# Layer 2 of a four-layer graph network: values in pairs of quarters, and some transposed tiles copied by one engine

**Profiler page.** The page is one execution under the profiler, slowest core; times in us unless marked ns, Lnnn a source line. Parts: engine busy times, 40 slices in busy tenths (PEclk is TensorE's granted clock), DMA queues, the critical chain, the costliest instruction groups (busy, mean ns, idle before and its releaser), DMA issues.

```text
span 284.4 us, 5279 instructions; the slowest of 8 cores (281.7 to 284.4 us)
## 1 busy us (share of the span) xinstructions
PE 249.5 (88%) x2005; PEld 136.0 (48%) x2005; DVE 238.7 (84%) x437; ACT 211.1 (74%) x314; POOL 175.2 (62%) x119
## 2 busy tenths in 40 slices
PE   3979689899897989989999999999997398689885
PEld 3442122223134678946767777777764122122323
DVE  4567998998998588697998999999857999999953
ACT  3355767678768599876799899888844999889911
POOL 4017187597644500119999999999400679988940
PEclk9999999999999799999999999999999869897999
DMA  6899000000000020002440000000000000000002
GB/s 120 246 331 303 9 0 3 0 2 0 0 2 2 0 76 0 0 3 74 148 148 3 2 2 0 2 2 0 5 2 0 0 2 0 0 2 0 0 0 76
DMA packets 3912, 11.15 MB, mean 39 GB/s; under 512 B 688, under 2 KB 944, under 8 KB 3888
## 3 DMA queue, kind: packets, MB, share of 16 engines
q1 hardware_dynamic: 3600, 10.16, 11.6%
q10 hardware_dynamic: 288, 0.66, 0.9%
HBM read 10.29 MB, written 0.52 MB: 38 GB/s over the span
## 4 chain that ended last, share of the span: by engine, by line
PE 62%; DVE 20%; ACT 7%; DMA 6%; issue 4%; SPq 0%; DVEq 0%; ACTq 0%
PE psum L537 11%; PE acc L964 8%; PE acc L670 7%; PE acc L810 6%; PE psum L788 6%; DMA edge<-in_adjT 4%; DVE ring L1781 3%; PE psum L773 3%; PE psum L646 3%; PE acc L773 3%; PE acc L957 2%; ACT ring L1067 2%; PE psum L654 2%; DVE ring L1427 2%; DVE tiles L1781 1%
## 5 line engine op out<-in xcount | busy, mean ns | idle before, releaser
L523 POOL TENSOR_TENSOR tiles<-tiles,edge 128x1024 f32<-128x1024 f32 x20 | 46.9, 2379 | 21.6 <-ACT tiles L1244 21.6
L1067 ACT ACTIVATE ring<-psum 128x1024 f32<-128x1024 f32 x32 | 31.1, 1021 | 17.3 <-PE psum L654 17.3
L1630 DVE CUSTOM_DVE_ANT_0 ring<-psum,maskB 128x1024 f32<-128x1024 f32 x32 | 39.0, 1217 | 0.0
L487 POOL TENSOR_SCALAR maskB<-v 128x1024 bf16<-128x1024 int32 x8 | 28.9, 3637 | 15.1 <-DVE hn L1335 8.1
L1155 ACT ACTIVATE ring<-ring,small 128x1024 f32<-128x1024 f32 x32 | 36.7, 1145 | 0.2 <-DVE small L1630 0.2
L964 PE MATMUL acc<-tiles,v 128*32 128x512 f32 x128 | 32.8, 659 | 1.6 <-POOL tiles L523 1.6
L537 PE MATMUL psum<-ident,ring 128*128 128x128 f32 x256 | 33.6, 274 | 0.0
L472 POOL TENSOR_TENSOR xs<-xs,tC 128x512 f32<-128x512 f32 x13 | 20.3, 1563 | 21.0 <-DVE tC L1437 21.0
L537 PEld LDWEIGHTS psum<-ident,ring 128*128 128x128 f32 x256 | 29.4, 141 | 5.6 <-issue 1.9
L1781 DVE SCALAR_TENSOR_TENSOR ring<-psum,vn,edge 128x1024 f32<-128x1024 f32 x24 | 29.0, 1277 | 0.4 <-PE acc L918 0.4
L1427 DVE TENSOR_SCALAR ring<-ring 128x1024 f32<-128x1024 f32 x26 | 23.4, 905 | 4.4 <-ACT ring L1067 4.0
(11 more groups left out here) (295 smaller groups left out, 658.4 us busy)
## 6 DMA issues: line engine op xcount, KB each, us to landing
edge<-in_adjT SPq DMA_DIRECT2D x8, 512.0 KB, 12.8
v<-in_adj SPq DMA_DIRECT2D x8, 512.0 KB, 3.3
rows<-in_rows ACTq DMA_DIRECT2D x1, 640.0 KB, 8.4
xin<-in_x SPq DMA_DIRECT2D x2, 256.0 KB, 3.7
out<-xs SPq DMA_DIRECT2D x2, 256.0 KB, 2.2
wT<-in_matrices SPq DMA_DIRECT2D x1, 320.0 KB, 14.2
wT<-in_matrices SPq DMA_DIRECT2D x1, 256.0 KB, 5.0
w<-in_L_gnn_W SPq DMA_DIRECT2D x2, 64.0 KB, 13.8
```

The lines of the kernel that those rows point to most:

```text
L487: pool.tensor_scalar(maskB[:, c, :], adj_stage[:, c % 2, :].bitcast(I32), 0.0, -BIG, ALU.is_equal, ALU.mult).then_inc(S["maskN_ready"], 1)
L523: pool.tensor_tensor(tile, tile, edge[:, n % T, :], ALU.mult).then_inc(S["p3_pool"], 1)
L1067: go(ring[:, u % RING, :], slot[slot0(u)], ACT.Exp, scale=SCALE).then_inc(S["e0_done"], 1)
L1630: v.tensor_tensor_reduce(out=ring[:, w % RING, :], in0=slot[1 - w % 2], in1=maskB[:, w // H0, :], scale=-SCALE, scalar=-FLOOR, op0=ALU.add ...
```

**Timings so far.**

| what | before |
|---|---|
| time, median of 3 runs | 286.58 us (286.13 to 288.6) |
| profiled execution: its own time / span of its slowest core | 286.25 us / 284.4 us |
| busy over the span: PE, DVE, ACT, POOL | 88%, 84%, 74%, 62% |
| busy in 170 to 180 us, in the loop of layer 2: PE, DVE, ACT, POOL | 10.00, 9.24, 8.85, 9.77 us of 10 |
| granted TensorE clock in that stretch | 1.00 |
| chain that ended last: PE, DVE, ACT, DMA | 62%, 20%, 7%, 6% |

**Task.**

```python
q = (x @ wq.T + bq).reshape(b, n, H, HD).transpose(0, 2, 1, 3)   # n = 1024, H = 4, HD = 32
k, v = ...
scores = jnp.einsum('bhnd,bhmd->bhnm', q, k) / jnp.sqrt(jnp.float32(HD))
scores = jnp.where(adj[None, None] == 0, -jnp.inf, scores)
attn = jnp.nan_to_num(jax.nn.softmax(scores, axis=-1), nan=0.0)
out = jnp.einsum('bhnm,bhmd->bhnd', attn, v)
out = out.transpose(0, 2, 1, 3).reshape(b, n, D_OUT)
return out @ wo.T + bo
```

**Modification.** The loop takes two quarters of the values in every second unit, in the place of one in every unit. Units 2, 6, 10, ..., 26 are copied whole by ScalarE; VectorE skips them, and the waits are counted accordingly.

```diff
+COPIED_WHOLE = range(2, UNITS2 - 4, H0)
...
+        def wait_even(eng, units):
+            eng.wait_ge(S["t2_even"], units - len([u for u in COPIED_WHOLE if u < units]))
...
                 def transposed(w):
                     pe.wait_ge(S["p2_ready"], w + 1)
-                    for i, copied in enumerate(("t2_even", "t2_odd")):
+                    for i in range(2):
                         if 0 < w < UNITS2 - 2:
-                            pe.wait_ge(S[copied], w)
+                            if i == 0:
+                                wait_even(pe, w)
+                            if i == 1 or w - 1 in COPIED_WHOLE:
+                                pe.wait_ge(S["t2_odd"], w)
                         transpose_half(transposed_at(w), ring[:, w % RING, :], i).then_inc(S["t2_psum"], 1)
...
                         pe.wait_ge(S["v_ready"], 3)
-                        pe.wait_ge(S["t2_even"], H0 * (blk + 1))
+                        wait_even(pe, H0 * (blk + 1))
                         pe.wait_ge(S["t2_odd"], H0 * (blk + 1))
...
-                    if w >= VALUES_LAG + H0:
-                        values((w - VALUES_LAG) // H0 - 1, (w - VALUES_LAG) % H0)
+                    if w >= VALUES_LAG + H0 and (w - VALUES_LAG) % 2:
+                        for part in ((w - VALUES_LAG) % H0 - 1, (w - VALUES_LAG) % H0):
+                            values((w - VALUES_LAG) // H0 - 1, part)
...
                 transposed(UNITS2 - 1)
+                values(T - 2, H0 - 2)
                 values(T - 2, H0 - 1)
...
-                    go(pT[w % PT_RING][:, HALF:N], transposed_at(w)[:, HALF:N], ACT.Copy).then_inc(S["t2_odd"], 1)
+                    cs = slice(0 if w in COPIED_WHOLE else HALF, N)
+                    go(pT[w % PT_RING][:, cs], transposed_at(w)[:, cs], ACT.Copy).then_inc(S["t2_odd"], 1)
...
-                    if w >= COPY_LAG:
+                    if w >= COPY_LAG and w - COPY_LAG not in COPIED_WHOLE:
                         copy_even(w - COPY_LAG)
```

**Predicted.** TensorE was taken to bound layer 2's loop. Pairs save about 4.6 us, whole copies give it back, and up to 1 us lost at edge operations is offset at start and end: 286.2 us, between 282.6 and 289.0 us.

**Outcome.** Run time went up by 1.6%.

| | before | after |
|---|---|---|
| time, median of 4 runs | 287.54 us (286.13 to 288.6) | 292.36 us (291.18 to 293.29) |
| ratio, 95% interval | | 1.0158 (1.0106 to 1.0209) |
| profiled execution: its own time / span of its slowest core | 286.25 / 284.4 us | 293.29 / 291.4 us |

The account below looks back on a forecast made before the run.

Parts of the forecast that it names:

- What the pairs save: Layer 2's loop, on TensorE: joining two quarters saves 0.33 us a pair, 0.66 us a group, about 4.6 us in all.
- The stall of 0.65 us a group: Layer 2's loop: TensorE waits for ScalarE's whole copy, 1.02 + 0.10 - 0.47 = 0.65 us in each group.
- "-0.66 + 0.65, about zero": Each group of four units: the pairs' saving of 0.66 us against the whole copy's stall of 0.65 us.
- the first units and the joined quarters at the end: Start and end of layer 2's loop: gain about as much as edge operations lose, up to 1 us.
- the forecast's 1 us: Four groups with a ScalarE edge operation: its next half copy perhaps 0.3 us late, up to 1 us lost.
- The rival: Layer 2's loop: whole copy hides behind existing waits, up to 4.6 us stay, 282.0 us; faster by over 1% had 0.22.

**Why the prediction was wrong.**

The forecast was no change, 286.2 us between 282.6 and 289.0 us; the measured time is 292.36 us, 1.6% slower. The main cause: ScalarE's copy of a whole transposed tile stands between two sets of transposes that share the one PSUM tile, in just the units that pairing has left with nothing but 0.47 us of scores to hide it. In each group of four units (from one small transpose to the next) 1.19 us go by from the end of the one set to the start of the other, so TensorE, busy without a gap before, stands idle for 0.72 us, and the transposes behind such a wait take 0.17 to 0.19 us more. The loop, measured from VectorE's third row maximum of the 32 to its last, takes 65.0 us and not 61.2 us.

- **What the pairs save was right: 0.33 us a pair, 0.66 us in a group of four units.** In the trace after, two quarters take 1.01 us and the scores of every unit 0.47 us. With the pairs alone a group takes 8.43 us against 8.74 us before, as 0.34 us are given back for another reason, told below.
- **The stall of 0.65 us a group was close but short.** It was put together of a copy of 1.02 us, 0.10 us for two hand-overs and the 0.47 us of scores in parallel. The copy took 1.03 us, the hand-overs 0.02 us and 0.14 us: 1.19 - 0.47 = 0.72 us.
- **The step that failed is the sum "-0.66 + 0.65, about zero", which left out what the transposes cost behind a wait.** Eight transposes took 0.87 us where their weights are loaded ahead of time, and 1.03 to 1.07 us where they wait for a copy first; the first load then starts behind the wait. This comes twice in a group, behind the whole copy and in the other unit with no values behind the last. With it the sum is -0.66 + 0.72 + 0.19 + 0.17 = +0.42 us, and the group grew from 8.75 us to 9.17 us; the five groups between the first and the sixth small transpose lost 2.3 us (46.03 against 43.73 us, on core 0). The Trainium skill, "TensorE: Matmul & The Clock Gate", section "Part 2: What happens when you issue a matmul", says that weight loads are pulled ahead of running matmuls. The trace agrees where no wait stands between: the first load began 0.40 us ahead of the transposes, and only 0.03 to 0.06 us ahead behind a wait. The trace before had this price in it: the chain of waits there has eight transposes at 1.02 or 1.03 us wherever their loads begin late, as in the first units and behind a quarter with no scores between (0.07 us ahead in both):

```profile
142.74 1.03 PE psum L537 x8
...
200.31 1.02 PE psum L537 x8
```

- **That the first units and the joined quarters at the end would gain up to 1 us failed outright.** The start of the loop, from the third row maximum to the first small transpose, went from 15.34 to 16.89 us; with the 2.3 us of the groups that makes the 3.8 us of the loop. The pairs alone cost 0.25 us of it and the whole copies alone 0.69 us. The traces show where the 1.55 us go, as two whole copies fall in the start. The first, of unit 2, has ScalarE in the chain of waits: the transposes of unit 5 end 11.13 us after the third row maximum, and 11.14 us with the whole copies alone, against 10.61 us before and 10.60 us with the pairs alone. From there on the change takes 1.03 us more than before, the pairs alone 0.27 us and the whole copies alone 0.16 us: the second copy, of unit 6, has the same 1.19 us with only scores to fill it as those of the groups. The sixth and last group, which has joined quarters too, went from 7.24 to 7.29 us.
- **The edge operations on ScalarE (1.14 to 1.24 us each, on the edge weights, between its units) mattered less in the groups than the forecast's 1 us:** the three groups with one took 9.20 to 9.30 us, 0.03 to 0.13 us over the others. The fourth lies in the start, in the chain of waits; it lies there with the pairs alone too, which lost 0.25 us.
- **The rival, that the copy would hide behind waits that the loop has anyway, found no such waits in the groups.** TensorE had none there before. In the first units VectorE was busy for 9.96 us of 10 before, with a row maximum every 1.74 us, and the scores waited for it; the whole copy did not hide there either, but cost some 0.53 us (11.13 against 10.60 us above).

The runs show the cause as a clash of the two parts. The loop took 61.2 us before; with the pairs alone it took 60.3 us (kernel 0.9966 of before, 0.9922 to 1.0010), with the whole copies alone 62.6 us (1.0038, 1.0000 to 1.0076). Together they would come to -0.9 + 1.4 = +0.5 us, and took 65.0 us, +3.8 us. With the same pairs and as many whole copies, moved one unit to where a pair of quarters follows, it took 60.7 us (0.9995, 0.9937 to 1.0053). With ScalarE still copying the whole tile but signalling each half by itself, it took 63.0 us (1.0092, 1.0060 to 1.0124). So in the groups neither pairing nor ScalarE's extra work is the loss; where the copy falls is. The start of the loop keeps 0.66 us of loss with the copies moved, 0.25 us with no whole copy. The relief of VectorE (9.29 us busy of 10 before, 8.37 us after, part of which is the slower loop) bought nothing that shows: with the whole copies alone, which relieve it as much, the loop was 1.4 us longer.

The 3.8 us of the loop are 1.3% of the time, inside the interval of 1.1% to 2.1%; whether the little that is over has a cause of its own, the runs can't tell.

**What to carry to other kernels.**

When work is gathered to save switches, look at what its old, even spread was hiding: each small piece may have been the cover of a hand-over (the copy of a result by one engine before the next may write) on a buffer that has no second copy. For every wait on such a buffer, compare the hand-over (copy plus both signals) with the work that stands in its gap, unit by unit and not on average, and add what the engine pays to start behind a wait. If one engine is to copy more, put the long copy where the long work follows: here one unit's shift was worth 4.3 us of the loop.

**What the runs showed of the hardware.**

- Leaving the narrow products with the values (32 output rows each) for full ones costs 0.20 us: in the groups of every kernel here that has single quarters the scores took 0.66 to 0.67 us behind them, and in every kernel 0.46 to 0.47 us behind transposes, a small transpose or a projection (now and then 0.52 or 0.53 us with the pairs alone and with the copies one unit earlier). The scores' weight loads begin late there too: 0.07 us ahead of the scores behind a quarter, 0.27 us behind transposes. The Trainium skill, "TensorEngine Tiling (Array Packing)", section "Key Properties", says that a change of tiling mode drains the engine. The traces fit it, with that 0.20 us.
- Hand-overs between engines are not even: from the end of the transposes to the start of ScalarE's copy 0.02 us, from the end of the copy to the next transposes 0.14 us (the ends of TensorE's instructions are modelled in the profile).
- An engine can lose time without a visible gap: with a quarter in every unit and the whole copies, the transposes behind a copy that came just in time took 1.03 us and not 0.87 us, in a stretch where TensorE is shown busy for 10.00 us of 10. What shows it is their own time and the weight loads' row, with 0.38 us of idle time before them.
